# Layer 0 of a two-layer convolution kernel: which engine issues the map transfers

## The diff under test

In layer 0, GpSimd issues the eight loads of a window, after its pooled sums and ahead of the sum of x. SyncE has the stores alone: mean rows first, then the max rows that ScalarE had issued, then x and ups.

```diff
 # SyncE
-                        if got := stage(img, j, u, WINDOW):
...
-                                sp.wait_ge(maps_stored[1 - k], MAP_DMAS * (uses(img, j, u - WINDOW + 1, 2) + 1))
-                            wait(sp, atts_b, n - 1)
...
-                                for tap in range(SHIFTS):
-                                    sp.dma_start(win[LANES * r + tap:LANES * (r + 1):SHIFTS, k, :, HALO - tap:HALO - tap + W],
-                                                 rows).then_inc(win_loaded[k], 16)
-
-                        if got := stage(img, j, u, SUMMED):
...
-                            sp.dma_start(x1_rows[here], fs[:, v, :].rearrange("p (r w) -> p r w", w=W)).then_inc(x1_stored[v], 16)
-                            sp.dma_start(up_dram[here], ups_rows[:, v % UPS]).then_inc(up_stored[v % UPS], 16)
                         if got := stage(img, j, u, MAPPED):
...
                                 sp.dma_start(maps[images, bass.ds(HALO + first_row(t) + r, 1), 1].rearrange("a r w -> (a r) w"),
                                              mean_rows[LANES * r:LANES * r + SET, k, :]).then_inc(maps_stored[k], 16)
+
+                        if got := stage(img, j, u, MAPPED):
...
+                            sp.wait_ge(maxes_out, n + 1)
...
+                                sp.dma_start(maps[images, bass.ds(HALO + first_row(t) + r, 1), 0].rearrange(
+                                    "a r (k w) -> (r k) a w", w=LANES),
+                                    max_rows[WB * r:WB * (r + 1), k, :].rearrange("p (a w) -> p a w", w=LANES)
+                                    ).then_inc(maps_stored[k], 16)
+
+                        if got := stage(img, j, u, SUMMED):
...
+                            sp.wait_ge(up_rows, ROWS * (n + 1))
...
+                            sp.dma_start(x1_rows[here], fs[:, v, :].rearrange("p (r w) -> p r w", w=W)).then_inc(x1_stored[v], 16)
+                            sp.dma_start(up_dram[here], ups_rows[:, v % UPS]).then_inc(up_stored[v % UPS], 16)
 # GpSimd, after the pooled sums and ahead of the sum of x
+                        if got := stage(img, j, u, WINDOW):
...
+                                pool.wait_ge(maps_stored[1 - k], MAP_DMAS * (uses(img, j, u - WINDOW + 1, 2) + 1))
+                            wait(pool, atts_b, n - 1)
...
+                                for tap in range(SHIFTS):
+                                    pool.dma_start(win[LANES * r + tap:LANES * (r + 1):SHIFTS, k, :, HALO - tap:HALO - tap + W],
+                                                 rows).then_inc(win_loaded[k], 16)
 # ScalarE
-                        if got := stage(img, j, u, MAPPED):
...
-                                act.dma_start(maps[images, bass.ds(HALO + first_row(t) + r, 1), 0].rearrange(
...
```

More of the change, by code:

```diff
@@ L343, in body @@
                     def body(img, j, u):
-                        if got := stage(img, j, u, WINDOW):
[L346 to L351, removed]
-                                sp.wait_ge(maps_stored[1 - k], MAP_DMAS * (uses(img, j, u - WINDOW + 1, 2) + 1))
-                            passed(sp, passed_sp)
-                            wait(sp, atts_b, n - 1)
[L355 to L361, removed]
-                                for tap in range(SHIFTS):
-                                    sp.dma_start(win[LANES * r + tap:LANES * (r + 1):SHIFTS, k, :, HALO - tap:HALO - tap + W],
-                                                 rows).then_inc(win_loaded[k], 16)
-                        if got := stage(img, j, u, SUMMED):
[L367 to L371, removed]
-                            sp.dma_start(x1_rows[here], fs[:, v, :].rearrange("p (r w) -> p r w", w=W)).then_inc(x1_stored[v], 16)
-                            sp.dma_start(up_dram[here], ups_rows[:, v % UPS]).then_inc(up_stored[v % UPS], 16)
                         if got := stage(img, j, u, MAPPED):
@@ L383, in body @@
                                              mean_rows[LANES * r:LANES * r + SET, k, :]).then_inc(maps_stored[k], 16)
+                        if got := stage(img, j, u, MAPPED):
+                            at, t, n = got
+                            k = (u - MAPPED) % 2
+                            images = bass.ds(SET * at, SET)
+                            sp.wait_ge(maxes_out, n + 1)
+                            passed(sp, passed_sp)
+                            for r in range(ROWS):
+                                sp.dma_start(maps[images, bass.ds(HALO + first_row(t) + r, 1), 0].rearrange(
[3 more added lines that the diff above has]
+                        if got := stage(img, j, u, SUMMED):
+                            at, t, n = got
+                            v = slot(u, SUMMED)
+                            sp.wait_ge(up_rows, ROWS * (n + 1))
+                            passed(sp, passed_sp)
+                            here = bass.ds(P * at, P), bass.ds(first_row(t), ROWS)
+                            sp.dma_start(x1_rows[here], fs[:, v, :].rearrange("p (r w) -> p r w", w=W)).then_inc(x1_stored[v], 16)
+                            sp.dma_start(up_dram[here], ups_rows[:, v % UPS]).then_inc(up_stored[v % UPS], 16)
                     steps(sp, body)
@@ L413, in body @@
                             pool.tensor_tensor(pool_sum[:, :, :], pairs[:, :, :, 0], pairs[:, :, :, 1], ALU.add).then_inc(pool_sums, 1)
+                        if got := stage(img, j, u, WINDOW):
+                            at, t, n = got
+                            k = (u - WINDOW) % 2
+                            if isinstance(n, int) and n == N - 1:
+                                pool.wait_ge(maps_stored[1], MAP_DMAS * (N // 2))
+                            else:
+                                pool.wait_ge(maps_stored[1 - k], MAP_DMAS * (uses(img, j, u - WINDOW + 1, 2) + 1))
+                            wait(pool, atts_b, n - 1)
+                            for r in range(SET):
+                                (a, h), (a_next, h_next) = windows_of(r)
+                                first = maps[bass.ds(SET * at + a, 1), bass.ds(first_row(t) + 2 * h, TAPS + 1)]
+                                step = (a_next - a) * IMG_MAPS + 2 * (h_next - h) * ROW_MAPS
+                                rows = bass.AP(first.tensor, first.offset, [[W, 2 * (TAPS + 1)], [step, 2], [1, W]],
+                                               first.const_val, first.runtime_checks)
+                                for tap in range(SHIFTS):
+                                    pool.dma_start(win[LANES * r + tap:LANES * (r + 1):SHIFTS, k, :, HALO - tap:HALO - tap + W],
+                                                 rows).then_inc(win_loaded[k], 16)
                         if got := stage(img, j, u, ADDED):
@@ L484, in body @@
                                            bias=gate_bias[:, bass.ds(at, 1)]).then_inc(gates, 1)
-                        if got := stage(img, j, u, MAPPED):
[L487 to L492, removed]
-                                act.dma_start(maps[images, bass.ds(HALO + first_row(t) + r, 1), 0].rearrange(
-                                    "a r (k w) -> (r k) a w", w=LANES),
-                                    max_rows[WB * r:WB * (r + 1), k, :].rearrange("p (a w) -> p a w", w=LANES)
-                                    ).then_inc(maps_stored[k], 16)
                     steps(act, body)
```

## The computation

```python
# layer 0; x is (8, 32, 512, 512) float32
v = _gn(x)                                        # group norm
m, a = 2x2 max of v, 2x2 mean of v
gate = sigmoid((m + a) * mlp_w + 2 * mlp_b)
out = conv1x1(concatenate([v * gate, v]), conv_w) + conv_b
cm, ca = max over channels of out, mean over channels of out
att = conv7x7(concatenate([cm, ca]), convout_w) + convout_b
x = x + sigmoid(att) * out
# layer 1: running maxima of x in four directions, a 1x1 convolution, a sum
...
```

## The kernel as it stood

| what | value |
|---|---|
| time, median of 3 runs | 7680.87 us (7675.62 to 7686.04) |
| profiled execution, time / span | 7734.85 us / 7733.2 us |
| 1000 to 4500 us (layer 0): busy PE, DVE, ACT, POOL | 2379.84, 2592.45, 1675.17, 1743.87 us |
| the same stretch: granted clock, DMA share, GB/s | 0.81, 0.66, 222 |
| 5000 to 7700 us (layer 1): busy PE, DVE, ACT, POOL | 2350.95, 2639.56, 672.84, 633.00 us |
| store x, store ups (SyncE), load xs (GpSimd): KB each, issue to landing | 1024.0, 7.0 us; 1024.0, 9.1 us; 1024.0, 7.3 us |

### Profiler output for the unedited kernel

One profiled execution on the slowest core, in us unless ns is written; L12 is line 12 of the kernel. 1 busy time (PEld: TensorE's weight loads), 2 busy tenths in 40 slices (PEclk: granted clock), 3 DMA queues, 4 the chain that ended last, 5 costly groups with the idle time before them and its releaser, 6 DMA issues. The chain is left out here.

```text
span 7733.2 us, 192549 instructions
## 1 busy us (share of the span) xinstructions
PE 5307.4 (69%) x72024; PEld 2141.7 (28%) x72024; DVE 6502.8 (84%) x6987; ACT 2744.8 (35%) x3334; POOL 2797.5 (36%) x2068
## 2 busy tenths in 40 slices
PE   0003676767666666676666666768888888888888
PEld 0001222222222222232222232223333333333333
DVE  9997777777777777777777777779999999999999
ACT  0001444444444444444444444422222222222222
POOL 0001545454555454454445454422222222222222
PEclk9999888788888877888778888889999999999999
DMA  9994666666666666666666666689888888988887
GB/s 414 425 428 185 220 228 220 230 218 229 220 226 221 214 222 210 224 225 219 225 216 222 225 220 219 209 307 331 309 308 309 307 311 284 310 312 306 311 306 229
DMA packets 557837, 2040.59 MB, mean 264 GB/s; under 512 B 159424, under 2 KB 159808, under 8 KB 426096
## 3 DMA queue, kind: packets, MB, share of 16 engines
q1 hardware_dynamic: 355952, 1485.51, 53.6%
q0 software_dynamic: 119296, 537.15, 20.5%
q10 hardware_dynamic: 81920, 8.45, 0.9%
HBM read 1208.47 MB, written 822.28 MB: 263 GB/s over the span
## 5 line engine op out<-in xcount | busy, mean ns | idle before, releaser
L607 PE MATMUL banks<-win,wa 32*32 32x512 f32 x32768 | 2519.7, 716 | 1318.1 <-DMA win<-maps 1254.8
L422 POOL TENSOR_TENSOR fs<-fs,xs 128x2048 f32<-128x2048 f32 x256 | 1161.0, 4535 | 1956.4 <-DVE ups_rows L555 1943.1
L607 PEld LDWEIGHTS banks<-win,wa 32*32 32x32 f32 x32768 | 947.5, 119 | 2108.7 <-issue 2060.0
L520 DVE SCALAR_TENSOR_TENSOR fs<-banks,fs 128x1024 f32<-128x1024 f32 x512 | 626.0, 1223 | 1000.2 <-ACT banks L432 982.9
L617 PE MATMUL banks<-xs,w_mix_now 32*32 32x512 f32 x8192 | 1393.8, 727 | 49.9 <-issue 30.0
L794 ACT ACTIVATE yt<-banks,st 128x512 f32<-128x512 f32 x1024 | 648.1, 684 | 1984.8 <-PE banks L832 1706.3
L770 POOL DMA_DIRECT2D out_y<-yt x1024 | 613.1, 605 | 2041.5 <-ACT yt L794 2001.3
L432 ACT ACTIVATE banks<-banks,vecs 128x1024 f32<-128x1024 f32 x512 | 557.1, 1088 | 2104.8 <-PE banks L607 1718.4
L617 PE MATMUL banks<-gated,w_mix_now 32*32 32x512 f32 x8192 | 1289.1, 682 | 6.2 <-issue 6.1
L555 DVE TENSOR_TENSOR ups_rows<-fs,ups_rows 128x512 f32<-128x512 f32 x1024 | 706.0, 689 | 31.2 <-POOL fs L422 4.9
L934 DVE TENSOR_TENSOR down<-xt,down 128x512 f32<-128x512 f32 x1024 | 703.4, 687 | 0.0
(11 more groups left out here) (85 smaller groups left out, 5644.1 us busy)
## 6 DMA issues: line engine op xcount, KB each, us to landing
xa<-in_x SPq DMA_DIRECT2D x128, 2048.0 KB, 23.4
xs<-in_x POOLq DMA_DIRECT2D x256, 1024.0 KB, 7.3
x<-fs SPq DMA_DIRECT2D x256, 1024.0 KB, 6.8
ups<-ups_rows SPq DMA_DIRECT2D x256, 1024.0 KB, 9.1
xt<-x SPq DMA_DIRECT2D x256, 1024.0 KB, 9.4
up<-ups SPq DMA_DIRECT2D x128, 2048.0 KB, 12.4
out_y<-yt POOLq DMA_DIRECT2D x1024, 256.0 KB, 9.3
win<-maps SPq DMA_DIRECT2D x2048, 64.0 KB
```

The source lines that it names most:

```text
L422: pool.tensor_tensor(fs[:, v, :], fs[:, v, :], xs[:, v, :], ALU.add).then_inc(x1s, 1)
L520: dve.scalar_tensor_tensor(rows, att_half[e], 1.0, rows, ALU.mult, ALU.mult, accum_out=x1_sums[:, e, bass.ds(n, 1)]).then_inc(products[e], 1)
L607: last = pe.matmul(banks[lanes(a), 4 + 2 * e + g, :], wa[lanes(r), h, e, :], win[lanes(r), (u - ATTEND) % 2, place, SHIFTS * h:SHIFTS * h ...
```

## Measured

The edit saved 5.5% of the run time.

The changed kernel takes 7253.95 us (median of four runs, 7248.11 to 7269.81) against 7678.24 us before: ratio 0.9453, 95% interval [0.9431, 0.9475]. The profiled execution spans 7246.6 us, that of before 7733.2. All of that difference lies in layer 0: the first matmul of layer 1 starts at 5088.4 us before and at 4602.0 us after, 486.4 us of the 486.6 us between the spans. Between 1000 and 4500 us 231 tiles pass instead of 205, 15.15 us a tile instead of 17.07. The profiled execution of before was itself a slower one, 7734.85 us against the median of 7678.24, so the 1.92 us a tile between the profiles (491 us over 256 tiles) is more than the 424 us between the times.

What follows compares the result with a forecast made beforehand. GpSimd was to bound layer 0: a 14.1 us round plus 1.2 us of friction, 15.3 us a tile against 17.07; 256 x 1.77 saves 450 us, layer 1 untouched. Predicted 7230 us, range 6980 to 7620.

Steps and rivals of the forecast that it cites:

- Late maps: Layer 0, SyncE: window loads come late because four small map stores queue behind 2 MB of x and ups.
- No engine is full there: Layer 0 before, 1000 to 4500 us: 17.07 us a tile, while VectorE is busy for only 12.6 us a tile.
- The 6.53 us: SyncE before: from the end of the map stores' issue at 2521.66 us to the next window loads at 2528.19.
- a circuit over two tiles: Layer 0 before: mean store's start to the end of window issue takes 17.16 us and spans two tiles of the pipeline.
- The new circuit: Layer 0 after: attention, means, map issues, landings and window issue, 26 us for two tiles, binding less than GpSimd.
- half the attention: Term of the layer 0 circuit after the change, put at 5.5 us.
- means and copies: Term of the layer 0 circuit after the change, put at 2 us.
- GpSimd's round: Layer 0 after: sums 4.54, 2.38, 1.04, x load with gap 1.35, eight issues 4.8; 14.1 us, over VectorE's 12.6.
- Eight map issues: SyncE after the change: issue of mean and max stores, put at 8.3 us.
- The max stores' 4.44 us: ScalarE's issue time for the max stores before, which the change adds to SyncE.
- friction: GpSimd after: 1.2 us a tile allowed because a stall for maps also stops its in-order sum of x.
- The way to slower: Loads of 32 rows at 1.2 us each make GpSimd's round 18.9 us, about 8150 us; slower had chance 0.23.

## Review

### Why the prediction was right, and where its steps missed

The prediction was 7230 us, the measured time is 7253.95, a gain of 424 us where 450 were forecast. The main cause: before, every tile went through one closed round on SyncE, which issued the small map stores behind 2 MB of big stores, waited for the maps to land, and only then issued the eight window loads. That round was the 17.07 us of a tile: 4.05 us of waiting for maps, 13.0 us of issues and the steps between them, and no other wait of weight. With only the window loads, and the wait for maps ahead of them, moved to GpSimd the kernel took 7297.36 us (ratio 0.9522 of the full change's 0.9453), which is 4.78 of 5.47 per cent, 87% of the gain, and SyncE then idled 9.6 us a tile.

**Late maps were named as the cause, rightly; the store order was a second way to the same gain, not a further one.** With the mean stores put ahead of x and ups alone the kernel took 7330.08 us (ratio 0.9563), 80% of the gain. The two do not add: with the windows on GpSimd, the order with the max rows left on ScalarE gave 7295.52 us (ratio 0.954), no better than the window move alone (0.9522). With the order alone the wait for maps hardly fell, 4.05 to 3.6 us a tile; the time outside waits did, 13.0 to 11.6, and SyncE's round of 15.5 us still set the pace. With the windows moved a tile took 15.35 us, and GpSimd was busy for 12.6 of them.

**"No engine is full there" failed.** It was read from busy times, in which SyncE does not stand. SyncE had no slack: it issued, or it waited for map stores to land, and for nothing else of weight. The 6.53 us that the prediction read between the map stores and the next window loads were one step's; the wait was 4.05 us on average. Nor was it part of a circuit over two tiles: SyncE takes its instructions in order, so the whole round passed once for each tile. How much of that round is the time of the issues, and how much the drain of the transfers, is open: four extra stores on SyncE, 2.6 us a tile, cost the kernel before 187 us, 0.73 us a tile, and the wait for maps gave way from 4.05 to 1.8 us.

**The new circuit was put at 26 us over two tiles, 13 a tile, and no run measures that sum.** Its 2.5 us for the landing of a window load were a median of 5.3 us in the changed kernel; no run measures its 5.5 us for half the attention or its 2 us for means and copies. With half of GpSimd's sum of x left out a tile still took 14.22 us, which would fit a circuit longer than 13 us and does not prove one. In the forecast the circuit lay below GpSimd's round, so the time did not hang on it.

**Eight map issues were put at 8.3 us; they take 3.6 us in one step of the changed kernel (1.73 and 1.82) and 4.1 in the next.** The mean stores' price had been read where they are issued behind the big ones (a median of 852 ns each; 268 ns with the order alone changed). The max stores' 4.44 us came from one slow step: on ScalarE the four took 2.8 us on average.

**GpSimd's round was put at 14.1 us, with 1.2 us of friction.** It measures 12.53 us busy and 0.82 us of gap ahead of its x load, 13.35 us, with 1.8 us of other idle time: 1.01 ahead of the windows (half of it for the max rows to land) and 0.68 ahead of the sum of x among it. Two errors of half a microsecond and more cancel, and 15.15 us stands beside the 15.3 forecast. The forecast also took its 17.07 us a tile from a profiled execution 57 us above the median time; from there to 15.15 us would be 491 us of gain, and 424 came. That the forecast lies within 24 us is in part luck. The window issue was 4.06 us for the 4.8 taken from layer 1's stores.

**GpSimd sets the new pace, as forecast, but not alone.** With half of its sum of x left out, 2.17 us a tile less, the kernel took 7040.27 us and a tile 0.93 us less; the idle time ahead of the windows took 1.1 us back.

**The way to slower did not come.** It needed 1.2 us of GpSimd for one window load; one takes 0.51 us.

**What the prediction did not price: the max rows' place.** With means and max rows both on SyncE behind the big stores the kernel took 7474.55 us (ratio 0.9755), 220 us more than with the change. Behind the means and ahead of the big stores they are worth the last 0.9 per cent (ratio 0.954 without that move, 0.9453 with it). GpSimd's idle time ahead of the windows falls by it from 1.7 to 1.0 us a tile, the wait for max rows in that from 1.0 to 0.5. ScalarE's sigmoid no longer waits behind its own issues (489.6 us in 3500), though its idle time ahead of the sigmoid is no shorter. How much each of these two gives was not taken apart.

The Trainium skill's page "DMA: Bandwidth & Descriptors", section "Issuing engines are not separate DMA queues", says that transfers begun by several engines share the same DMA engines, and that spreading them saves only the time to start them, which it calls usually small beside the transfer. On the sharing the traces agree: in the changed kernel an x load that GpSimd issued within 4 us behind SyncE's two big stores took a median of 11.6 us to land, the others 7.6. The time to start one load is the smaller part here too: a window load of 64 KB took SyncE 0.58 us to start, and landed a median of 2.4 to 5.3 us after GpSimd issued it. But eight in a row took SyncE 6.2 us of a 17.07 us tile, and taking them off SyncE, together with the wait for maps ahead of them, brought most of the gain.

### What to carry to other kernels

Sum up SyncE's issues and waits for one tile before calling no engine full: an engine that only issues DMAs shows no busy time, and if its sole wait is for transfers that it issued itself, its round can be the pace. The wait can stretch and shrink, so issues added or removed need not count in full (2.6 us added cost 0.73 here). Keep a wait for a small transfer off the engine that has to issue the next ones, and issue small stores that someone waits for ahead of big ones. Two cures for one closed round need not add; try each alone, and expect the engine that takes over the issues (here GpSimd, 12.53 us busy of 15.15) to be the next limit.

### What the runs showed of the hardware that was not expected

- The issue of a small store depends on what was issued just before it on its queue: four-partition mean stores of 8 KB took a median of 852 ns on SyncE right behind two stores of 1 MB, 268 ns when ahead of them, with the same stores. With the windows on GpSimd and the big stores still ahead it stayed at 945 ns.
- The issue of the same 64 KB window load took a median of 504 ns on GpSimd and 581 ns on SyncE; eight of them, from the first start to the last end, 4.5 and 6.2 us on average.
- The x load issued by GpSimd lands later now, a median of 11.3 us after its issue instead of 7.3; VectorE's maximum waits for it 318.2 us in the stretch, 1.4 us a tile, where that was 42.6 us before. The window loads that now follow it on the same queue are not the reason: with the windows moved alone it landed after 6.3 us. What goes with it is SyncE's store of ups shortly before. In the changed kernel 152 of 231 x loads were issued within 4 us behind it and took a median of 11.6 us, the other 79 took 7.6; in the kernel before 20 of 205 were, with 11.1 and 7.3 us; with the windows moved alone none was. No run sets this distance by itself. The x loads of the changed kernel, then with the windows moved alone, with KB and median us to landing:

```profile
xs<-in_x POOLq DMA_DIRECT2D x231, 1024.0 KB, 11.3
xs<-in_x POOLq DMA_DIRECT2D x228, 1024.0 KB, 6.3
```

- TensorE's granted clock in the stretch rose from 0.81 to 0.87, as its idle time before the attention matmuls fell from 1082.9 to 534.2 us; the mean of one such matmul went from 720 to 687 ns. What of the gain the faster matmuls gave was not taken apart.
